# The first two bodies of attention issued between the products of the routed expert blocks, and the order of scatter, gate and rotary work on GpSimd

## What was changed

The scatter counts its two transfers of a tile on two semaphores and waits for both, at the same places as before. Attention's bodies -2 and -1 leave the attention block: their steps on PE, ACT and DVE are issued behind the steps of the routed blocks that the table `BEFORE` names, their transfers stand in SP's loop of the experts, and the fronts of items 0 and 1, with the memsets ahead of them, run on GpSimd behind the scatter. To make room, several tiles of the experts are views of attention's tiles, `HB` is 3, the routed blocks transpose into one bank `aux[0]`, the moved rounds use one bank, and the 45 moved maxima products use one bank where they had three. Attention then starts with body 0. The gather of batch 0 stands in body 0 behind the front. The added answers, Tanh and `silu` of batch b move from body 4b to body 4b + 1: the additions to slots 2 to 17, Tanh to slot 20, and on GpSimd `silu` and both halves of `combine` for item 4b ahead of that body's front. The gathers of later batches move one body later.

```diff
@@ prologue
+            ahead.begin_sync(sp)            # w_all, bias, cosine, sine
             sp.wait_ge(zero_ok, 1)
@@ experts
-    HB = 4
+    HB = 3
...
-        v_pad = sb("v_pad", [P, T + 2])
-        lepe = sb("lepe", [P, T])
+        v_rows, lepe = ffn["v_rows"], ffn["lepe"]
...
-        y_ps = psum[4:6]
-        aux = [psum[6], psum[7]]
+        y_ps = psum[HB:HB + 2]
+        aux = [psum[5], psum[6]]
-        moved_in = sem("f_moved_in")
+        moved_in = [sem(f"f_moved_in{i}") for i in range(TOPK)]
@@ SP's loop
                 if k >= DEEP:
                     store(k - DEEP)
+                ahead.sync(sp, k)
@@ the scatter
-                      .then_inc(moved_in, 16)
+                      .then_inc(moved_in[k], 16)
                 if t % 2 == 1:
-                    pool.wait_ge(moved_in, 16 * TOPK * (t + 1))
-            pool.wait_ge(moved_in, 16 * TOPK * TILES)
+                    for k in range(TOPK):
+                        pool.wait_ge(moved_in[k], 16 * (t + 1))
+            for k in range(TOPK):
+                pool.wait_ge(moved_in[k], 16 * TILES)
+            pool.wait_ge(hid_full, hids_before(SHARED))
+            pool.wait_ge(turn_full, 2 * B)
+            ahead.gpsimd(pool)
@@ prepare
-                elif k == 1:
-                    pe.wait_ge(turn_ok, 2 * B)
-                if k >= 2:
-                    pe.wait_ge(x_lo_ok, k - 1)
+                else:
+                    pe.wait_ge(x_lo_ok, k)
...
-                    last = nc.tensor.transpose(aux[k % 2][:, t * P:(t + 1) * P], x_tok[k % DEEP][:, t, :],
+                    last = nc.tensor.transpose(aux[0][:, t * P:(t + 1) * P], x_tok[k % DEEP][:, t, :],
@@ PE, ACT and DVE loops of the experts
                 if i >= LAG:
                     down(*order[i - LAG])
+                if i < len(order) and u >= SHARED:
+                    ahead.tensor(pe, u - SHARED, q)
...
+                if u >= SHARED:
+                    ahead.scalar(act, u - SHARED, q)
                 if next_at(u, q):
                     split(u + 1 - SHARED)
...
                 if q == LAG and u > 0:
                     output(u - 1)
+                if u >= SHARED:
+                    if u == SHARED and q == 3:
+                        dve.wait_ge(hid_full, hids_before(SHARED))
+                        dve.wait_ge(conv_ok, B)
+                    ahead.vector(dve, u - SHARED, q)
                 if next_at(u, q):
                     split(u + 1 - SHARED)
@@ attention
-    GATHER_AT, ADD_AT, TANH_AT = 0, 8, 28
+    ADD_AT, TANH_AT = 2, 20
...
-            for n in range(-2, N + 1):
+            for n in range(N + 1):
                 body(n, n % 2)
...
+        def gated_in(n):
+            return n // HG if 0 <= n < N and n % HG == 1 else None
...
-            return psum[r] if r < len(psum) else shared_ps
+            return first_round_ps if n < 0 else shared_ps
+        def max_bank(par, k, lone_bank):
+            return first_max_ps if lone_bank else m_ps[(k + par) % MB]
...
+        def pe_maxima(pe, m, par, k, lone_bank=False):
...
+            pe.wait_ge(max_ok, HALVES * (m + 2) + (MB + k if lone_bank else turn(par, k)))
...
+        def begin_pool(pool):
+            for i in range(2):
+                nc.gpsimd.memset(v_st[i][:, :, :, D:D + 1], 1.0).then_inc(v_pad_ok, 1)
+                nc.gpsimd.memset(v_st[i][:, :, :, D + 1:ROWS], 0.0).then_inc(v_pad_ok, 1)
+            for mask in (q_mask[0], k_mask[0]):
+                nc.gpsimd.memset(mask[:, :, :].bitcast(F32), 0.0).then_inc(mask_ok, 1)
+            for f in range(2):
+                front(pool, nc.gpsimd, f, f, Chain(pool, pool_own, f * FRONT_STEPS, passed))
+                if f == 0:
+                    values(pool, 0, 0)
...
+        BEFORE = {(1, 0): (-2, AT_QKV[0]), (1, 2): (-2, AT_QKV[1]),
+                  (6, 0): (-1, AT_K[0]), (6, 1): (-1, AT_K[1]), (6, 2): (-1, AT_Q[0]), (6, 3): (-1, AT_Q[1]),
+                  (7, 1): (-1, AT_QKV[0]), (7, 3): (-1, AT_QKV[1])}
+        FIRST_MAX = 9
+        for i in range(LEAD):
+            BEFORE[FIRST_MAX + i // 4, i % 4] = (-1, SLOTS - LEAD + i)
...
+            def sync(sp, step):
+                if step == 10:
+                    wait_apart(sp, raw_ok, 4, passed)
+                    sp.wait_ge(mask_ok, 2)
+                    place_masks(sp, -1, 1)
+                if step == ROUTED:
+                    place_shift(sp, 0, 0, 0)
@@ gathers of the later batches
-                if n == -1:
-                    gather(0, 0, KT * TOPK)
-                elif n > 0 and n % HG > 0 and n // HG + 1 < B:
-                    cuts = (0, 6, 10, KT * TOPK)
-                    gather(n // HG + 1, cuts[n % HG - 1], cuts[n % HG])
+                b = (n + 2) // HG
+                if n % HG != 1 and 1 <= b < B:
+                    cuts = {2: (0, 6), 3: (6, 10), 0: (10, KT * TOPK)}
+                    gather(b, *cuts[n % HG])
@@ GpSimd's body
-                if type(n) is int and n == -1:
+                if n == 0:
                     for mask in (q_mask[1], k_mask[1]):
                         nc.gpsimd.memset(mask[:, :, :].bitcast(F32), 0.0).then_inc(mask_ok, 1)
-                if after(n):
-                    combine(n - 1, 1 - par, 1, base)
+                if after(n) and gated_in(n) is None:
+                    combine(n - 1, 1 - par, 1, own.take(POOL_OUT))
+                if gated_in(n) is not None:
+                    silu(gated_in(n))
+                    combine(n - 1, 1 - par, 0, own.take(POOL_OUT))
+                    combine(n - 1, 1 - par, 1, own.take(POOL_OUT))
                 if own_front(n):
                     front(pool, nc.gpsimd, n + 2, par, ...)
                 if m:
                     values(pool, n + 1, 1 - par)
-                if batch_of(n) is not None:
-                    silu(batch_of(n))
+                if n == 0:
+                    gather(0, 0, KT * TOPK)
                 gathers(n)
-                if a:
+                if a and batch_of(n) is None:
                     combine(n, par, 0, own.take(POOL_OUT))
```

More of the change, by code:

```diff
@@ L74, in settle, with __init__, take, prologue @@
             self.eng.sem_inc(self.passed, 1)
-def prologue(nc, keep, ffn, io, psum):
+class OwnSteps:
+    def __init__(self, taken):
+        self.taken = taken
+    def take(self, steps):
+        first = self.taken
+        self.taken += steps
+        return first
+def prologue(nc, keep, ffn, io, psum, ahead):
     QT = BT
@@ L284, in _, with experts @@
             last.then_inc(logit_ok, 1)
-def experts(nc, keep, ffn, io, psum):
+def experts(nc, keep, ffn, io, psum, ahead):
     SHARED = NCH
@@ new lines, in own_front, with place_shift @@
+        def own_front(n):
+            return has(n)[2]
+        def place_shift(sp, m, par, h):
+            wait_apart(sp, shift_t_ok, 2 * m + h + 1, passed)
+            sp.wait_ge(qmask_in[par], 16 * J * (m // 2 + 1))
+            for j in range(J):
+                rows = slice(j * ROWS + SHIFT, j * ROWS + SHIFT + 2)
+                src = shift_t[h][j * 2 * CT:(j + 1) * 2 * CT, :].bitcast(F32)
+                sp.dma_start(q_raw[par][rows, h * CH:(h + 1) * CH].bitcast(F32),
+                             src).then_inc(shift_in[h], 16)
@@ new lines, in place_masks @@
+        def place_masks(sp, n, par):
+            for j in range(J):
+                rows = slice(j * ROWS, j * ROWS + SHIFT)
+                sp.dma_start(q_mask[1 - par][rows, j, :].bitcast(F32),
+                             q_raw[1 - par][rows, :].bitcast(F32)).then_inc(qmask_in[1 - par], 16)
+            for j in range(J):
+                sp.dma_start(k_mask[1 - par][j * ROWS:(j + 1) * ROWS, j, :].bitcast(F32),
+                             k_raw[1 - par][j * ROWS:(j + 1) * ROWS, :].bitcast(F32)).then_inc(kmask_in[1 - par], 16)
@@ new lines, in pe_rounds @@
+        def pe_rounds(pe, n, par, slot):
+            for kind, part, r in at(n, slot):
+                bank = round_bank(n, r)
+                if kind in "kq":
+                    pe.wait_ge(front_ok, 3 * (n + 2))
+                if kind == "shift":
+                    pe.wait_ge(shift_ok, 2 * (n + (part == 0)) + part + 1)
+                if kind == "out":
+                    pe.wait_ge(pv_out, QH * (n - part) + part + 1 + 1)
+                pe.wait_ge(round_free, r + 1)
+                if kind == "shift":
+                    nc.tensor.matmul(bank[0:J * 2 * CT, 0:P], shift[part][:, :, :, :].rearrange("p j i t -> p (j i t)"),
+                                     ident_r[:, :], start=True, stop=True).then_inc(round_full, 1)
+                    continue
+                f = n + 2
+                for t in range(CT):
+                    tile = part * CT + t
+                    if kind == "qkv":
+                        last = nc.tensor.matmul(bank[:, t * W:(t + 1) * W], xnT[:, (f // HG * KT + tile) * P:(f // HG * KT + tile + 1) * P],
+                                                w_all[:, f % HG, :], start=True, stop=True)
```

(48 more changed lines are left out.)

406 lines of the change are left out of this document (182 added, 224 removed).

## The computation

```python
xn = _layernorm(x, axis=-1)                      # x: (4, 1024, 128)
# attention
qkv = (xn @ w_qkv.T + b_qkv).reshape(b, n, 3, H, D).transpose(2, 0, 3, 1, 4)   # H = 16, D = 8
q, k, v = (qkv[0], qkv[1], qkv[2])
q = jax.nn.elu(q) + 1.0
k = jax.nn.elu(k) + 1.0
q = _apply_rope(q, sin, cos)
k = _apply_rope(k, sin, cos)
attn = softmax(einsum('bhnd,bhmd->bhnm', q, k) * scale)
attn_out = einsum('bhnm,bhmd->bhnd', attn, v)
s = attn_out + lepe                              # lepe: depthwise conv of v over 3 tokens
# experts
def _experts_mlp(x, g, W1, b1, W2, b2):
    xn = _rmsnorm(x, g)
    h = jax.nn.gelu(einsum('btc,ech->bteh', xn, W1) + b1, approximate=False)
    return einsum('bteh,ehc->btec', h, W2) + b2
h_s = _experts_mlp(u, g_shared, ...).sum(axis=-2)          # 2 shared experts, 512 hidden
scores = sigmoid(u @ centroids)                            # 8 routed experts
gpk, i_topk = jax.lax.top_k(scores, 2)
h_r = (gpk / scores.sum(-1) * routed_all[i_topk]).sum(axis=-2)
g = silu(u + h_s + h_r)
out = x + s * g
```

## Where the time went without the edit

| | before |
|---|---|
| median of 3 runs | 1270.93 us (1269.33 to 1273.13) |
| the profiled execution | 1271.2 us |
| its span from the first to the last instruction | 1269.2 us |
| mean granted TensorE clock | 0.957 of full |
| PE busy | 1189.4 us, 94% |
| DVE busy | 866.9 us, 68% |
| ACT busy | 769.7 us, 61% |
| POOL busy | 381.3 us, 30% |

### Its profile

One profiled execution on the slowest core, in us unless ns is written; L12 is line 12 of the kernel. 1 busy time (PEld: TensorE's weight loads), 2 busy tenths in 40 slices (PEclk: granted clock), 3 DMA queues, 4 the chain that ended last, 5 costly groups with the idle time before them and its releaser, 6 DMA issues.

```text
span 1269.2 us, 19016 instructions
## 1 busy us (share of the span) xinstructions
PE 1189.4 (94%) x6756; PEld 751.9 (59%) x6756; DVE 866.9 (68%) x1617; ACT 769.7 (61%) x1413; POOL 381.3 (30%) x462
## 2 busy tenths in 40 slices
PE   4899969999577999999999999999999999999997
PEld 4788869999444455555545555554555555555542
DVE  6633222322467888788898888889788888878870
ACT  5544435555203676776667777666766766776776
POOL 0066610000443605325161441506234051530000
PEclk7799989999757999999999999999999999999999
DMA  8011145565212010111011011110101021010100
GB/s 307 10 42 43 41 130 159 165 175 159 59 33 59 3 29 20 33 28 39 17 27 33 17 33 28 41 36 6 32 16 37 24 45 34 4 33 3 35 3 5
DMA packets 69998, 64.85 MB, mean 51 GB/s; under 512 B 23952, under 2 KB 57616, under 8 KB 69392
## 3 DMA queue, kind: packets, MB, share of 16 engines
q1 hardware_dynamic: 65808, 55.24, 16.4%
q0 software_dynamic: 4096, 8.40, 2.3%
HBM read 30.06 MB, written 18.35 MB: 38 GB/s over the span
## 4 chain that ended last, share of the span: by engine, by line
PE 64%; DVE 5%; DMA 2%; POOL 2%; issue 1%; ACT 0%; SPq 0%; POOLq 0%; DVEq 0%
PE pa L1143 21%; PE pa L1155 19%; PE pa L1166 17%; PE pa L1200 2%; PE pa L1190 2%; DVE neg_half L1297 2%; DMA picked<-answers,slot_i 2%; DVE acc L1353 1%; PE pa L1195 1%; POOL picked L1042 1%; DVE expd L869 0%; DVE v_raw L870 0%; PE pa L1183 0%; DVE pre L1326 0%; POOL rope L879 0%
## 5 line engine op out<-in xcount | busy, mean ns | idle before, releaser
L1297 DVE TENSOR_REDUCE neg_half<-pa 128x1 f32<-128x512 f32 x1024 | 645.8, 683 | 126.8 <-PE pa L1166 117.6
L1228 ACT ACTIVATE prob<-pa 128x512 f32<-128x512 f32 x1024 | 550.0, 598 | 238.1 <-PE pa L1143 228.3
L1143 PE MATMUL pa<-q_raw,k_mask 128*128 128x512 f32 x1024 | 435.1, 430 | 0.3 <-DVE neg_half L1297 0.2
L1166 PE MATMUL pa<-k_raw,q_mask 128*128 128x512 f32 x1024 | 415.6, 414 | 16.2 <-DVE neg_half L1297 13.6
L1143 PEld LDWEIGHTS pa<-q_raw,k_mask 128*128 128x128 f32 x1024 | 192.1, 188 | 236.2 <-ACT prob L1228 170.6
L1155 PE MATMUL pa<-prob,v_st 128*32 128x512 f32 x2048 | 273.3, 606 | 0.9 <-ACT prob L1228 0.7
L1166 PEld LDWEIGHTS pa<-k_raw,q_mask 128*128 128x128 f32 x1024 | 198.2, 194 | 65.9 <-DVE neg_half L1297 33.6
L1081 POOL TENSOR_TENSOR result<-attn,acc 128x128 f32<-128x128 f32 x32 | 14.7, 461 | 397.0 <-DVE attn L1339 380.5
L577 ACT ACTIVATE hidden<-ps,w 128x512 f32<-128x512 f32 x92 | 63.3, 688 | 70.1 <-PE ps L488 70.1
L505 PEld LDWEIGHTS ps<-w,hidden 128*128 128x128 f32 x736 | 94.4, 191 | 6.2
L505 PE MATMUL ps<-w,hidden 128*128 128x128 f32 x736 | 96.6, 275 | 0.0
(11 more groups left out here) (164 smaller groups left out, 1084.4 us busy)
## 6 DMA issues: line engine op xcount, KB each, us to landing
k_mask<-k_raw SPq DMA_DIRECT2D x64, 128.0 KB, 2.4
w<-in_w SPq DMA_DIRECT2D x23, 322.0 KB, 4.0
q_mask<-q_raw SPq DMA_DIRECT2D x64, 96.0 KB
slots<-zero SPq DMA_DIRECT2D x4, 1472.0 KB, 12.1
w_raw<-in_w SPq DMA_DIRECT2D x23, 256.0 KB, 3.1
x_tok<-slots SPq DMA_DIRECT2D x23, 256.0 KB, 3.5
answers<-y_tok SPq DMA_DIRECT2D x23, 256.0 KB, 2.3
x_q<-in_x SPq DMA_DIRECT2D x4, 512.0 KB, 5.8
```

Of the source, the lines that this page charges most:

```text
L1143: nc.tensor.matmul(score_bank(n, par, s)[:, :], k_mask[par][:, j, kt * P:(kt + 1) * P], q_raw[par][:, qh * CH:(qh + 1) * CH], start=True, ...
L1166: nc.tensor.matmul(m_ps[(k + par) % MB][:, :], q_mask[par][:, j, qt * P:(qt + 1) * P], k_raw[par][:, kh * CH:(kh + 1) * CH], start=True, s ...
L1228: nc.scalar.activation(prob[s // J % 2][:, j, :], score_bank(n, par, s)[:, :], ACT.Exp, scale=SCALE)\
L1297: nc.vector.tensor_reduce(out=neg_half[par][:, qt, j, kh:kh + 1], in_=m_ps[(k + par) % MB][:, :], axis=AX.X, op=ALU.max, negate=True)\
```

## A guess before measuring

PE was taken to bound attention and the routed blocks, with a 57.7 us lead-in in which it mostly waits. Removing that for 27.0 us of added cost gives 30.7 us less: 1240 us, range 1228 to 1257.

## On the chip

New time over old: 0.9743, so faster.

The changed kernel takes 1238.56 us (median of 4 runs, 1236.78 to 1241.13), the kernel before 1271.74 in the same comparison: a ratio of 0.9743, 95% interval 0.9719 to 0.9766. Forecast were 1240, between 1228 and 1257. The profiled execution took 1238.83 us, with a span of 1237.0 as against 1269.2. That the number came out so close is luck in part: the scatter cost 6 us that the forecast had at nothing, outside its bounds, while the single bank of the maxima cost 4.6 us less than forecast and attention gave 3.5 us that were not forecast.

A forecast was written before the change was run, and what follows sets the result against it.

The forecast's parts named there:

- What goes: Lead-in between the attention block's start and the first score: scores can start at once, 57.7 us less.
- PE work in the blocks: Routed blocks: moved maxima products, qkv and k/q rounds and one shift cost 15.8 us, which can't be hidden.
- The mask wait and the clock: Block 9: first maxima product waits 3.4 us for mask transfers (bounds 0 to 6); half clock behind it costs 1.5 (0 to 4).
- The loads queued behind the masks: SP's loads for blocks 10 and 11 come later behind the mask transfers, but stay hidden with about 2 us to spare.
- The single bank: Routed blocks: PE waits 0.45 us in each of 11 blocks for DVE's reduction; 5.5 us taken, bounds 0 to 11.
- The scatter: GpSimd's transfers ahead of the routed blocks: splitting the count over two semaphores changes 0 us, bounds 3 us each way.
- The gather: Batch 0's gather: DVE's wait moves from body 0 to body 1, 7.8 us against 7.94, counted 0, bounds -8 and +4.
- silu: Attention on GpSimd: silu ahead of the front is hidden, with covers of 12 us.
- rival 4: Attention: silu late for slot 37's out or the front in four bodies, 20 to 30 us, about 1268; 4%.
- Rival 1: Routed blocks: each maxima product puts its whole 1.5 us cycle in PE's path, 1292 us; 5%.
- rival 2: First gather: DVE is not late for it, so the 7.9 us wait goes, 1232 us; 10%.
- Rival 3: Routed blocks: GpSimd's fronts hold up DVE's w_lo, 5 us in all, 1245 us; 12%.

The follow-up runs named there:

- last run: Changed kernel with one scatter semaphore, half the first gather ahead of the front, q_mask transfers one step earlier, k_mask transfers five steps later than those: 1221.29 us, ratio 0.9612.

## Afterwards

### Why the prediction was right, and where it was not

- **What goes**: 57.55 us, forecast 57.7. The reading of the lead-in as a stretch in which TensorE has only the two bodies to do holds. The prediction names the half clock level for its maxima; the run with the maxima behind the blocks shows VectorE's reductions as what set their pace.
- **PE work in the blocks**: 45 products take 7.83 - 0.08 - 6.82 = 0.93 per block of four, 0.23 each, as taken from the chain. The six rounds, with the exponentials between Gelus, lengthen the stage up to the mask wait by 6.7 us (1.2 up to the first y_tok, 5.5 over the next seven intervals, 53.21 as against 47.67). Some 0.7 of this comes back in the next interval, which without a wait is 7.15 (last run) and not 7.83. That leaves 6.0, and the terms for them gave 6.0. `HB` 3 and the one `aux` bank cost nothing that shows: in the routed stage TensorE waits for the first `x_tok` and for `q_mask` alone.
- **The mask wait and the clock**: 3.68 us for a forecast of 3.4. The interval took 12.48 - 7.15 - 3.68 = 1.65 more, for a clock term of 1.5. The windows behind TensorE's idle time (columns as above):

```profile
251.00:252.00 1.00, 1.00 (x2) 0.82 (x3) 0.18 (x1) 0.00 (x0) 1.00 (x2) 0.53 0.93 209
252.00:253.00 1.00, 1.00 (x4) 0.69 (x3) 0.51 (x1) 0.00 (x0) 0.29 (x1) 0.50 0.93 197
```

  The loads queued behind the masks were called hidden with 2 us to spare. They are hidden under the mask wait itself; when it goes, `x_tok` is late by 1 to 2.3 us.
- **The single bank**: the term that was wrong within its bounds. "PE comes after two steps and two products, 3.19 + 0.46 = 3.65", VectorE after 4.1, so "it waits 0.45 in each of 11 blocks", with 5.5 taken. From the product of a block's second step to that of its fourth, in the changed kernel:

```profile
262.71 0.48 PE L1017 MATMUL ps<-k_raw,q_mask 128*128 128x512 f32 x1
263.23 0.69 DVE L1097 TENSOR_REDUCE neg_half<-ps 128x1 f32<-128x512 f32 x1 [1.57 <-PE ps L1017]
263.84 0.68 DVE L714 TENSOR_TENSOR w_lo<-w_raw,w_hi 128x512 fp32r<-128x512 f32 x1
264.44 0.74 DVE L717 SCALAR_TENSOR_TENSOR x_lo<-ps,gain_r,x_hi 128x512 fp32r<-128x512 f32 x1
265.10 0.68 DVE L708 TENSOR_TENSOR y_tok<-ps,w 128x512 f32<-128x512 f32 x1
265.70 0.68 DVE L1097 TENSOR_REDUCE neg_half<-ps 128x1 f32<-128x512 f32 x1
266.43 0.50 PE L1017 MATMUL ps<-k_raw,q_mask 128*128 128x512 f32 x1
```

  The products start 3.72 us apart and not 4.1. The five operations take 3.15 us for 3.3, because each starts before the record of the last one ends. The rest is in the passages between the engines, for which the sum had 0.4 twice. No row shows 0.4: VectorE begins 0.52 us after the start of the product, which itself lasts 0.48, and the next product starts 0.05 behind the last reduction. So VectorE is late by 0.08 and not by 0.45, and the term is 0.9, not 5.5.
- **The scatter**: the step that failed outside its bounds. "The second wait of a pair is met by transfers issued beside the first": the transfers have landed as early as before, since a wait for the later of the two alone ends after 1.54 us, and yet the second wait adds 0.5 us as an instruction. The step failed in taking a wait that is already met to cost nothing. The bounds of 3 us were made from the issue gaps of 0.23 us, which hold no wait; no row of before has two waits in a row. It costs 8 us of GpSimd's time and 6 of TensorE's.
- **The gather**: 7.41 us in body 1, forecast 7.8, and the term 0 for its move holds. That it could be taken away was not in the forecast: in the changed kernel GpSimd idles 12.29 us in body 0 ahead of the front.
- **silu**: hidden, as said, but by 3 us and not by 12. The combine of the first half ends at 457.13, VectorE wants its buffer at 460.16. The 12 us are the cover towards the front's reader. Nearer is VectorE itself: at `out` it writes the next item's half into `attn`, which this combine must have read. With the order turned round, rival 4's mechanism came about at 30.7 us; its price had been 20 to 30.
- **Rival 1** (lock step) and **rival 2** (the gather hides) did not happen. **Rival 3** came about in small: beside the fronts two of the 23 `w_lo` took 1.51 and 0.93 us in place of 0.69, 1.1 us in all, and TensorE shows no wait there., which the prediction takes as agreeing with this rival, are another case: that operation reads one tile, the memset beside it reads none, and `w_lo` reads two.

The 3.45 us won in attention were forecast as 0. The first 1.8 are won between the first score and the exponential of body 1 (80.89 us in place of 82.70), and 0.9 to 1.3 come off each batch behind it: the exponentials of bodies 1, 5, 9 and 13 are 30.56, 31.90, 32.82 and 33.73 us ahead of those of before. The tail gives 1.5 back. Which of the moved steps does this (additions, silu or gather) was not tried apart, and stays open.

### What to carry to other kernels

Work moved from a lead-in, where every step waits for another engine, into a stretch where one engine is always busy costs that engine's time and the waits that it brings along. The maxima took 27.3 us by themselves, at VectorE's pace; between the blocks they took about 16.7: 10.5 of products, 0.9 for the one bank, 3.7 of waiting for the masks and 1.65 at the lower clock behind it. A margin is to be taken to the nearest instruction that waits for the moved work, not to the one that the move is about. And an edit that only splits a count is still an instruction on its engine: price each wait as one, and see what sits in the queue behind transfers that are moved.

### What was not expected of the hardware

- A second semaphore wait in a row on GpSimd adds 0.5 us: 2.02 us behind every fourth transfer with both waits, 1.53 to 1.57 with the later of them alone, or with one semaphore.
- Operations of VectorE on 512 columns that follow each other without a wait start about 0.60 us apart, though each is recorded with 0.68.
- How much a gap of TensorE costs behind itself varies. First score to the exponential of body 0 took 18.14, 18.91, 18.97 and 19.88 us in four of these kernels, at the same idle time of 3.8 to 4.0 us ahead of it. The five executions of one of them (one semaphore) lie between 1229.8 us at a mean clock of 0.981 and 1236.3 at 0.974, so gains of 1 to 2 us beside such a gap can't be told from one median.
